# Recurrent attention with a gated feed-forward on eight cores: products summed in one bank with times on the partitions

## Chip, cores and metric

The kernel runs on the eight NeuronCores of one Trainium2 chip. Every core takes one of eight sequences (512 times by 128 channels) and the same weights; the cores do not talk to each other. The metric is the device time of the slowest core in microseconds (us). Engines are named as in the profile: PE (TensorE matmuls) and PEld (its weight loads), DVE (VectorE), ACT (ScalarE), POOL (GpSimd), SP (the queue that issues most DMAs).

## What is computed

The reference, cut to what matters (sums run over 512 times; H*D = 1024 channels in 16 heads):

```
xn  = layernorm(x)
k   = exp(10i * (xn @ Wk));  v = xn @ Wv
rot = exp(i * t * freqs)
out = cumsum(v*rot)*conj(rot)*g_pos + cumsum(v*conj(roll(k,1)))*k*g_assoc   # real parts, / sqrt(t+1)
s   = out @ Wo
h   = gelu(rms_norm(xn) @ ternary(w_up));  g = silu(rms_norm(h) @ ternary(w_down))
return x + s*g
```

## The kernel before

The 1024 channels are handled in eight chunks of 128 (`CB`, index c), with channels on the partitions and 512 times along the free axis; a time is 4l + r, and even and odd r are kept apart (EVEN, ODD). Semaphores order five hand-written engine programs; each engine runs its own in order, so an instruction that waits holds up all that stand behind it on that engine.

**Start.** PE multiplies zeros (`warm_up`, L671) until the normalised input `xn` is there, then transposes it. Weights and transposed input are split in two fp32r parts, high and low, and a product takes three matmuls of 512 columns: high by high, high by low, low by high (`split_product`, L675). `k_low` (DVE) and `v_low` (POOL) make the low parts of the weights in three pieces: chunk 0, chunks 1 to 3, chunks 4 to 7.

**A chunk, association.** PE `keys(c)`; ACT `whole(c)` rounds the turns, DVE `fraction(c)` takes their fraction, ACT `key_trig(c)` gives cosine and sine (three instructions). PE `values(c)`; DVE `bind_even`, `bind_odd`, `scan_assoc`, `sum_odd`; POOL `probe_assoc`, `sum_probed`; PE `project_assoc(c)`: the output weights `wo` stationary, 512 times moving, summed into bank `ps_proj` with output channels on the partitions. At the end ACT copies that bank to `projT`, and `back(r)` transposes it onto the output tiles.

**A chunk, position.** PE `value_sums(p)`; ACT `outer_scaled(p)`; DVE `chunk_weights`, `bind_pos`, `scan_pos`; POOL `turn_back`, `y_sum`; PE `project_parts(p)` with weights that ACT scales in `part_weights(p)` (four instructions): four products of 128 columns, channels on the partitions. POSITION_AT says in which chunk p runs: chunks 3 and 5 run two of them (3 and 4; 6 and 7), chunks 6 and 7 none.

**Feed-forward.** Its steps are spread over the chunks: ternary weights in chunks 2 and 3, `up`/`hidden` (PE, ACT gelu) in 3, `h_back`/`copy_h` (transposes) in 4, `down` in 5, silu last.

**Tail.** After `values(7)` PE runs `project_assoc(5)`, `project_parts(6)` and `(7)`, then `project_lags` (products of the input with the lag weights, 15 matmuls), `back`, `spread` (position sums, transposed onto the output), and `assoc_onto_out` for chunks 6 and 7. DVE gates the even times as soon as they are complete, then the odd ones.

Of the kernel before, what the change touches and what calls it, by code (L numbers as in the profile page):

```python
# [7 lines left out]
ALU = mybir.AluOpType  # L8
# [14 lines left out]
R = 4  # L23
# [7 lines left out]
WARMERS = 24  # L31
# [5 lines left out]
ROUND = 1.5 * 2.0 ** 23  # L37
# [52 lines left out]
def build(nc, x, params, w_k, w_v, w_v_t, w_o, w_up_t, w_down_t, out):  # L90
    ctx = ExitStack()
    with ctx:
# [48 lines left out]
        turn_m, turn_r = sb("turn_m", [P, 2, T]), sb("turn_r", [P, 2, T])  # L141
# [8 lines left out]
        projT = sb("projT", [P, T])  # L150
        parts = sb("parts", [P, 4, NL])
# [4 lines left out]
        ps_k, ps_v, ps_pd, ps_share, ps_proj, ps_parts = bank[0:6]  # L156
# [21 lines left out]
        s_k, s_m, s_r, s_abs, s_sin, s_trig = (sem(n) for n in ("k_done", "turn_m_done", "turn_r_done", "abs_done", "sin_done", "trig_done"))  # L178
# [38 lines left out]
        def _(sp):  # L217
# [12 lines left out]
            for e in (EVEN, ODD):  # L230
                sp.wait_ge(s_fin, e + 1)
                sp.dma_start(out_t[:, e, :, :], parity(res, e)).then_inc(s_store, 16)
# [3 lines left out]
        def _(pool):  # L236
            def v_low(n):
                pool.wait_ge(s_wvhi, (1, 1, 2)[n])
                nc.gpsimd.tensor_tensor(piece(wv[1], n), piece(wv_in, n), piece(wv[0], n).bitcast(F32), ALU.subtract).then_inc(s_wvlo, 1)
# [30 lines left out]
            def input_rms():  # L270
# [6 lines left out]
                nc.gpsimd.tensor_tensor(rms, rms, rms_eps, ALU.add).then_inc(s_q, 1)  # L277
                pool.wait_ge(s_q, 3)
# [18 lines left out]
            input_rms()  # L297
            v_low(0)
# [5 lines left out]
            for c in range(CB - 1):  # L304
# [5 lines left out]
                if c == 0:  # L310
                    v_low(2)
# [5 lines left out]
        def _(dve):  # L317
            def fraction(c):
                dve.wait_ge(s_m, c + 1)
# [147 lines left out]
            for c in range(CB):  # L467
# [23 lines left out]
                if c == 0:  # L491
                    k_low(2)
# [11 lines left out]
            dve.wait_ge(s_gate, R)  # L504
            for e in (EVEN, ODD):
                dve.wait_ge(s_out, e + 1)
                nc.vector.tensor_tensor(parity(res, e), ps_out[e], parity(gt, e), ALU.mult).then_inc(s_res, 1)
                dve.wait_ge(s_res, e + 1)
                nc.vector.tensor_tensor(parity(res, e), parity(res, e), parity(xt, e), ALU.add).then_inc(s_fin, 1)

        @block.scalar
        def _(act):
# [24 lines left out]
            def whole(c):  # L537
                act.wait_ge(s_k, c + 1)
                need(act, s_r, c - 1)
                nc.scalar.activation(turn_m[:, c % 2, :], ps_k, ACT.Identity, bias=ROUND).then_inc(s_m, 1)  # L540

            def key_trig(c):
# [5 lines left out]
                nc.scalar.activation(trig[:, n, SIN, :], turn_r[:, c % 2, :], ACT.Sin, scale=-SIN_SCALE).then_inc(s_sin, 1)  # L548
# [71 lines left out]
            for c in range(CB):  # L620
# [6 lines left out]
                for p in POSITION_AT[c][1:]:  # L627
                    outer_scaled(p)
# [6 lines left out]
                if c == 2:  # L635
                    rotor_abs(2)
# [21 lines left out]
                if c + 1 < CB:  # L658
                    part_weights(c + 1)
                if c == 6:  # L660
                    act.wait_ge(s_hroot, 1)
                    nc.scalar.activation(h_rms[:, 2, :], h_rms[:, 1, :], ACT.Identity, bias=RMS_EPS).then_inc(s_heps, 1)
                    act.wait_ge(s_passoc, CB - 2)
                    nc.scalar.copy(projT[:, :], ps_proj).then_inc(s_projT, 1)
                    act.wait_ge(s_parts, CB)
                    nc.scalar.copy(parts[:, :, :].rearrange("p a l -> p (a l)"), ps_parts).then_inc(s_copied, 1)
# [3 lines left out]
        def _(pe):  # L670
# [28 lines left out]
            def project_parts(c):  # L699
                pe.wait_ge(s_y, 2 * (c + 1))  # L700
                pe.wait_ge(s_wpart, 4 * (c + 1))
                for n in range(4):
                    last = nc.tensor.matmul(ps_parts[:, n * NL:(n + 1) * NL], w_part[:, c, n, :], y[:, c % NY, n // 2, :],  # L703
                                            start=(c == 0 and n == 0), stop=(c == CB - 1), skip_group_check=True)
                last.then_inc(s_parts, 1)

            def project_assoc(c):
                pe.wait_ge(s_asummed, c + 1)
                nc.tensor.matmul(ps_proj, wo[:, c, :], assoc[:, c % NP, COS, :, :].rearrange("p e l -> p (e l)"),  # L709
                                 start=(c == 0), stop=(c == CB - 3), skip_group_check=True).then_inc(s_passoc, 1)  # L710
# [157 lines left out]
```

## Time and profile before

| what | value |
|---|---|
| median of 3 runs | 82.98 us (82.42 to 83.07) |
| profiled execution | 83.27 us |
| its slowest core (4): span | 81.5 us |
| the other cores' spans | 79.5 to 81.3 us |
| PE / PEld / DVE busy | 66.2 / 47.5 / 63.9 us |
| ACT / POOL busy | 55.1 / 59.2 us |

No engine is busy all the time: PE stands at 81% of the span and DVE at 78%. The busy shares are averages over stages, so they say little; what counts is, stage by stage, which engine ran without a gap and which wait ended last. Starts are us from the start of the span of core 4. A matmul's shown time overlaps the next one's, so the spacing of starts, or the chain of work that ended last, gives what a row of them takes. An fp32 product shows as two matmul records, so eight records are four products.

### The profile page before, as it was taken

What the parts mean: (1) busy time and instruction counts of PE and PEld (TensorE: products, weight loads), DVE (VectorE), ACT (ScalarE), POOL (GpSimd) and SP (SyncE); (2) the same over time, 40 slices, a digit from 0 to 9 for tenths busy, and PEclk for the clock granted to TensorE, in tenths of its full rate; (3) what the DMA queues carried; (4) which work ended last, traced back from release to release, by engine and by line L of the source; (5) the groups of instructions that cost most, each with busy time, mean ns of one, the idle gap of its engine ahead of it and who ended that gap; (6) DMA issues with size and microseconds to landing.
All of it is one profiled execution on the core that took longest, in us unless ns stands there. A gap on an engine that the chain in (4) does not pass through costs nothing.

```text
span 81.5 us, 1165 instructions; the slowest of 8 cores (79.5 to 81.5 us)
## 1 busy us (share of the span) xinstructions
PE 66.2 (81%) x321; PEld 47.5 (58%) x321; DVE 63.9 (78%) x142; ACT 55.1 (68%) x137; POOL 59.2 (73%) x66
## 2 busy tenths in 40 slices
PE   3999889489995990899472998979868999999920
PEld 1333467247661760748421884759727987999910
DVE  2299088899999989997998899895929799993160
ACT  4314279479994799993892449998899997690000
POOL 6748345996999789979926999899489789990000
PEclk9999999999999999957999579999999999999999
DMA  1368999400000000000000000000000000000003
GB/s 17 120 115 277 225 230 300 140 0 0 0 4 0 0 0 4 8 0 0 0 0 0 0 0 4 0 0 0 0 0 8 0 4 0 0 0 0 0 26 103
DMA packets 4166, 3.23 MB, mean 40 GB/s; under 512 B 320, under 2 KB 3392, under 8 KB 4160
## 3 DMA queue, kind: packets, MB, share of 16 engines
q1 hardware_dynamic: 4016, 3.15, 14.7%
q8 instruction: 2, 0.03, 0.2%
q14 instruction: 4, 0.03, 0.1%
q10 hardware_dynamic: 144, 0.02, 0.1%
HBM read 2.90 MB, written 0.26 MB: 39 GB/s over the span
## 4 chain that ended last, share of the span: by engine, by line
PE 41%; DVE 30%; ACT 16%; issue 8%; DVEq 1%; ACTq 0%
PE psum L673 10%; PE psum L682 10%; PE psum L703 8%; DVE assoc L368 4%; DVE turn_r L321 4%; DVE psum L361 4%; PE psum L709 3%; ACT w_part L563 3%; ACT h L579 3%; DVE assoc L353 3%; DVE assoc L372 3%; PE psum L768 2%; PE psum L762 2%; PE psum L727 2%; ACT outer L556 2%
## 5 line engine op out<-in xcount | busy, mean ns | idle before, releaser
L262 POOL TENSOR_TENSOR assoc<-assoc,trig 128x1024 f32<-128x1024 f32 x7 | 16.6, 2372 | 6.1 <-DVE assoc L372 6.1
L703 PEld LDWEIGHTS psum<-y,w_part 128*128 128x128 f32 x64 | 10.0, 227 | 3.5 <-issue 2.5
L250 POOL TENSOR_TENSOR turned<-pos_s,rot 128x512 f32<-128x512 f32 x8 | 10.7, 1336 | 0.9 <-DVE pos_s L347 0.8
L703 PE MATMUL psum<-y,w_part 128*128 128x128 f32 x64 | 10.0, 311 | 0.6 <-ACT w_part L563 0.6
L368 DVE TENSOR_TENSOR_SCAN assoc<-psum,assoc 128x255 f32<-128x255 f32 x16 | 10.1, 670 | 0.0
L563 ACT ACTIVATE w_part<-wo,coef 128x128 f32<-128x128 f32 x32 | 10.1, 395 | 0.0
L268 POOL TENSOR_TENSOR assoc<-assoc 128x512 f32<-128x512 f32 x7 | 9.4, 1336 | 0.5
L673 PE MATMUL psum<-warm_pe 128*128 128x512 bf16 x24 | 8.2, 521 | 1.2 <-DVE warm_pe L426 1.2
L331 DVE SCALAR_TENSOR_TENSOR psum<-psum,rot,outer 128x128 f32<-128x128 f32 x16 | 4.9, 354 | 3.2 <-ACT outer L556 2.2
L682 PE MATMUL psum<-xpd_hi,wv_hi 128*128 128x512 f32 x8 | 4.6, 575 | 3.5 <-DVE psum L331 3.1
L682 PE MATMUL psum<-xnT_hi,wv_hi 128*128 128x512 f32 x8 | 3.8, 479 | 4.3 <-DVE psum L361 4.2
L709 PE MATMUL psum<-assoc,wo 128*128 128x512 f32 x12 | 7.0, 670 | 0.0
L556 ACT ACTIVATE outer<-psum,rot 128x128 f32<-128x128 f32 x16 | 4.9, 363 | 2.6 <-PE psum L682 2.6
L321 DVE SCALAR_TENSOR_TENSOR turn_r<-turn_m,psum 128x512 f32<-128x512 f32 x8 | 5.4, 678 | 1.3 <-ACT turn_m L540 1.3
L673 PEld LDWEIGHTS psum<-warm_pe 128*128 128x128 bf16 x24 | 3.0, 128 | 5.9 <-issue 3.8
L361 DVE SCALAR_TENSOR_TENSOR psum<-psum,par,trig 128x512 f32<-128x512 f32 x8 | 6.0, 753 | 0.4
L353 DVE SCALAR_TENSOR_TENSOR assoc<-psum,par,trig 128x510 f32<-128x510 f32 x8 | 5.9, 740 | 0.5 <-ACT trig L550 0.5
L243 POOL TENSOR_TENSOR w_lag<-wo,coef 128x1536 f32<-128x1536 f32 x2 | 5.5, 2766 | 1.0 <-DVE coef L399 1.0
L540 ACT ACTIVATE turn_m<-psum 128x512 f32<-128x512 f32 x8 | 4.7, 583 | 2.1 <-PE psum L682 2.1
L372 DVE TENSOR_TENSOR assoc<-psum,assoc 128x512 f32<-128x512 f32 x8 | 5.5, 690 | 0.2
L716 PE MATMUL psum<-w_lag,wvt 128*128 128x384 f32 x16 | 5.5, 485 | 0.0
L547 ACT ACTIVATE trig<-turn_r 128x512 f32<-128x512 f32 x7 | 4.4, 624 | 1.4 <-DVE turn_r L321 1.4
(134 smaller groups left out, 172.0 us busy)
## 6 DMA issues: line engine op xcount, KB each, us to landing
wk_in<-w_k_dram SPq DMA_DIRECT2D x2, 256.0 KB, 6.0
wv_in<-w_v_dram SPq DMA_DIRECT2D x2, 256.0 KB, 5.5
wo<-w_o_dram SPq DMA_DIRECT2D x1, 512.0 KB, 7.1
wvt<-w_v_t_dram SPq DMA_DIRECT2D x1, 512.0 KB, 8.3
xt<-x_dram SPq DMA_DIRECT2D x1, 256.0 KB, 2.8
wu_in<-w_up_t_dram SPq DMA_DIRECT2D x1, 256.0 KB, 7.0
wd_in<-w_down_t_dram SPq DMA_DIRECT2D x1, 256.0 KB, 7.3
out_dram<-res SPq DMA_DIRECT2D x2, 128.0 KB, 2.3
```

The costliest lines, as they stand in the source:

```text
L250: nc.gpsimd.tensor_tensor(turned[:, :, :, :], pos_s[:, c % 2, :, :].unsqueeze(2).broadcast_to((P, 2, 2, NL)), chunk_rotors(c).unsqueeze(1) ...
L262: nc.gpsimd.tensor_tensor(rows, rows, trig[:, c % NT, :, :], ALU.mult).then_inc(s_aprobe, 1)
L268: nc.gpsimd.tensor_tensor(rows[:, COS, :], rows[:, COS, :], rows[:, SIN, :], ALU.add).then_inc(s_asummed, 1)
L321: nc.vector.scalar_tensor_tensor(turn_r[:, c % 2, :], turn_m[:, c % 2, :], ROUND, ps_k, ALU.subtract, ALU.subtract).then_inc(s_r, 1)
L353: nc.vector.scalar_tensor_tensor(assoc[:, c % NP, :, EVEN, 1:L], ps_v[:, 1:L].unsqueeze(1).broadcast_to((P, 2, L - 1)), gate_assoc[:, c:c ...
L361: nc.vector.scalar_tensor_tensor(ps_assoc, ps_v[:, L:T].unsqueeze(1).broadcast_to((P, 2, L)), gate_assoc[:, c:c + 1], trig[:, c % NT, :, 0 ...
L368: nc.vector.tensor_tensor_scan(row, ps_assoc[:, j, 0:L - 1], row, 0.0, ALU.add, ALU.add).then_inc(s_ascan, 1)
L563: nc.scalar.mul(w_part[:, c, n, :], wo[:, c, :], coef[:, c, n:n + 1]).then_inc(s_wpart, 1)
L673: nc.tensor.matmul(ps_k, warm_pe[:, 0:P], warm_pe[:, :], start=True, stop=True)
L682: last = nc.tensor.matmul(out, w[w_part][:, c * P:(c + 1) * P], data[x_part][:, :], start=(n == 0), stop=(n == 2))
L703: last = nc.tensor.matmul(ps_parts[:, n * NL:(n + 1) * NL], w_part[:, c, n, :], y[:, c % NY, n // 2, :], start=(c == 0 and n == 0), stop=( ...
L709: nc.tensor.matmul(ps_proj, wo[:, c, :], assoc[:, c % NP, COS, :, :].rearrange("p e l -> p (e l)"), start=(c == 0), stop=(c == CB - 3), sk ...
```

## The change

1. Sixteen zero products at the start instead of 24.
2. The fraction of the turns is made from an int32 rounding (`turn_n`), with the scale applied at ACT and DVE instead of in the weights. The instructions keep their number and shape. `k_low` becomes a plain difference and moves from DVE to POOL: pieces 0 and 1 among POOL's work at the start, piece 2 at the end of chunk 0, and `v_low(2)` from there to the end of chunk 1.
3. `project_assoc` and `project_parts` swap operands: the data are stationary and the weights move, so sums come out with times on the partitions. A chunk's association is four products of 128 columns instead of one of 512, straight into the bank of the result, `ps_total`; `project_parts` is two products of 256 columns instead of four of 128. `projT`, its copy and `back` go.
4. `project_lags` moves from after the last chunk's parts to chunk 5, ahead of `down`, with nine matmuls of 128, 256 and 384 columns instead of fifteen. One semaphore count now releases the gating of even and odd times together.
5. PE's order in chunks 1 to 5: `project_parts` of the chunk before now stands ahead of `value_sums`; in chunk 3, `up(0)` and `up(1)` go ahead of both, `up(2)` and `up(3)` after one `value_sums` each.
6. ACT: `part_weights(3)` and `(4)` move into chunk 2, ahead of the rotor and ternary work; in chunk 3 `hidden(2)` comes between the two `outer_scaled`.

```diff
-WARMERS = 24
+WARMERS = 16
@@ POOL
+            def k_low(n):
+                pool.wait_ge(s_wkhi, n + 1)
+                nc.gpsimd.tensor_tensor(piece(wk[1], n), piece(wk_in, n), piece(wk[0], n).bitcast(F32), ALU.subtract).then_inc(s_wklo, 1)
...
             input_rms()
+            k_low(1)
             v_low(0)
...
                 if c == 0:
+                    k_low(2)
+                if c == 1:
                     v_low(2)
@@ DVE
-                nc.vector.scalar_tensor_tensor(turn_r[:, c % 2, :], turn_m[:, c % 2, :], ROUND, ps_k,
-                                               ALU.subtract, ALU.subtract).then_inc(s_r, 1)
+                nc.vector.scalar_tensor_tensor(turn_r[:, c % 2, :], ps_k, TURNS, turn_n[:, c % 2, :],
+                                               ALU.mult, ALU.subtract).then_inc(s_r, 1)
...
-                    k_low(2)
                     rotor_r(1)
...
+            dve.wait_ge(s_out, 1)
             for e in (EVEN, ODD):
-                dve.wait_ge(s_out, e + 1)
@@ ACT
                 if c == 2:
+                    part_weights(3)
+                    part_weights(4)
                     rotor_abs(2)
...
                     hidden(1)
+                    outer_scaled(POSITION_AT[3][1])
+                    hidden(2)
                     outer_scaled(POSITION_AT[4][0])
-                    hidden(2)
...
-                if c + 1 < CB:
+                if c + 1 in (1, 2, 5, 6, 7):
                     part_weights(c + 1)
...
-                    act.wait_ge(s_passoc, CB - 2)
-                    nc.scalar.copy(projT[:, :], ps_proj).then_inc(s_projT, 1)
@@ PE
-                for n in range(4):
-                    last = nc.tensor.matmul(ps_parts[:, n * NL:(n + 1) * NL], w_part[:, c, n, :], y[:, c % NY, n // 2, :],
+                for side in range(2):
+                    last = nc.tensor.matmul(ps_parts[:, side * 2 * DM:(side + 1) * 2 * DM], y[:, c % NY, side, :], w_part[:, c, 2 * side:2 * side + 2, :].rearrange("p n m -> p (n m)"),
...
-                for e, later, tiles, lags in ((EVEN, 3, slice(0, 2), slice(0, 3, 2)), (EVEN, 2, slice(0, 1), slice(1, 2)), (EVEN, 1, slice(0, 1), slice(2, 3)),
-                                              (ODD, 3, slice(0, 1), slice(1, 2)), (ODD, 2, slice(0, 1), slice(2, 3))):
+                for later in range(1, R):
...
                 if c == 5:
+                    project_lags()
                     down()
-                if c == 6:
-                    project_lags()
-            pe.wait_ge(s_projT, 1)
-            for r in range(R):
-                back(r)
             pe.wait_ge(s_copied, 1)
             for r in range(R):
                 spread(r)
-            pe.wait_ge(s_asummed, CB - 1)
-            for e in (EVEN, ODD):
-                assoc_onto_out(CB - 2, e, assoc[:, (CB - 2) % NP, :, e, :], 1)
             pe.wait_ge(s_last, 1)
-            assoc_onto_out(CB - 1, EVEN, last, 2).then_inc(s_out, 1)
+            project_assoc(CB - 1, EVEN, last, 2)
+            project_summed(CB - 2)
```

In the orders below a row is source line, instruction, output and inputs, shape, and how many of them stand in a row. First PE from `values(6)` (chunk 5) on, before: `w_part` is `project_parts`, `xpd` is `value_sums(7)`, `wd` is `down`, L709 is `project_assoc`.

```order
L709 MATMUL psum<-assoc,wo 128x512
L682 MATMUL psum<-xpd_hi,wv_hi 128x512
L682 MATMUL psum<-xpd_lo,wv_hi 128x512
L682 MATMUL psum<-xpd_hi,wv_lo 128x512
L703 MATMUL psum<-y,w_part 128x128 x4
L752 MATMUL psum<-wd,hT 128x128 x16
L682 MATMUL psum<-xnT_hi,wv_hi 128x512
```

The same place after the change: `lag` is `project_lags`, L759 is `down`.

```order
L712 MATMUL psum<-wo,assoc 128x128 x4
L704 MATMUL psum<-w_part,y 128x256 x2
L682 MATMUL psum<-xpd_hi,wv_hi 128x512
L682 MATMUL psum<-xpd_lo,wv_hi 128x512
L682 MATMUL psum<-xpd_hi,wv_lo 128x512
L734 MATMUL psum<-lag_hi,xnT_hi 128x128
L734 MATMUL psum<-lag_hi,xnT_lo 128x128
L734 MATMUL psum<-lag_lo,xnT_hi 128x128
L734 MATMUL psum<-lag_hi,xnT_hi 128x256
L734 MATMUL psum<-lag_hi,xnT_lo 128x256
L734 MATMUL psum<-lag_lo,xnT_hi 128x256
L734 MATMUL psum<-lag_hi,xnT_hi 128x384
```

`value_sums(7)` now stands behind `project_parts(5)`, and the lag products stand ahead of `down` and of `values(7)`.

ACT from `whole(5)` (chunk 2) to the first step of `key_trig(5)` (chunk 3), before: `rot` rows are the rotors of the third group, `psum<-wu_in` and `psum<-wd_in` the signs of the ternary weights, `outer` is `outer_scaled(3)`.

```order
L540 ACTIVATE turn_m<-psum 128x512
L521 ACTIVATE rot<-rot_r 128x384
L525 ACTIVATE rot<-rot_r 128x384
L527 ACTIVATE rot<-rot 128x384
L575 ACTIVATE psum<-wu_in 128x512
L575 ACTIVATE psum<-wd_in 128x512
L556 ACTIVATE outer<-psum,rot 128x128 x2
L563 ACTIVATE w_part<-wo,coef 128x128 x4
L547 ACTIVATE trig<-turn_r 128x512
```

The same place after the change.

```order
L538 ACTIVATE turn_n<-psum 128x512
L561 ACTIVATE w_part<-wo,coef 128x128 x8
L519 ACTIVATE rot<-rot_r 128x384
L523 ACTIVATE rot<-rot_r 128x384
L525 ACTIVATE rot<-rot 128x384
L573 ACTIVATE psum<-wu_in 128x512
L573 ACTIVATE psum<-wd_in 128x512
L554 ACTIVATE outer<-psum,rot 128x128 x2
L545 ACTIVATE trig<-turn_r 128x512
```

Eight `part_weights` instructions now stand ahead of the signs; four have left the place after `outer_scaled(3)`, and four more the place after the last `hidden`.

## Rows read from the trace of the kernel before

**Rows 1.** Timeline, start: start us, us, instruction, count [idle before <-releaser]
```profile
1.24 8.18 PE L673 MATMUL psum<-warm_pe 128*128 128x512 bf16 x24 [1.24 <-DVE warm_pe L426]
...
6.24 1.11 DVE L447 TENSOR_SCALAR xn<-xt,mean_var,small 128x128 f32<-128x128 f32 x4
...
7.09 1.83 PEld L673 LDWEIGHTS psum<-warm_pe 128*128 128x128 bf16 x9 [0.18 <-issue]
...
7.89 1.01 POOL L279 TENSOR_TENSOR small<-small 128x4 f32<-128x4 f32 x1
```

**Rows 2.** Groups by form, low parts on DVE and POOL: busy us, mean ns
```profile
L376 DVE SCALAR_TENSOR_TENSOR wk_lo<-wk_in,wk_hi 128x512 fp32r<-128x512 f32 x1 | 1.6, 1618 | 0.0
...
L239 POOL TENSOR_TENSOR wv_lo<-wv_in,wv_hi 128x384 fp32r<-128x384 f32 x1 | 1.0, 1008 | 0.0
```

**Rows 3.** Timeline, DVE and POOL around the end of chunk 0
```profile
22.77 0.40 DVE L347 TENSOR_TENSOR_SCAN pos_s<-psum,prod 128x128 f32<-128x128 f32 x1
...
24.10 1.73 POOL L250 TENSOR_TENSOR turned<-pos_s,rot 128x512 f32<-128x512 f32 x1
...
24.62 1.01 DVE L413 TENSOR_TENSOR rot_r<-psum,rot_n 128x384 f32<-128x384 f32 x2
...
26.73 1.30 POOL L239 TENSOR_TENSOR wv_lo<-wv_in,wv_hi 128x512 fp32r<-128x512 f32 x1
```

**Rows 4.** Timeline, ACT and PE in chunks 1 to 3
```profile
28.49 0.57 ACT L540 ACTIVATE turn_m<-psum 128x512 f32<-128x512 f32 x1
...
32.30 1.28 ACT L563 ACTIVATE w_part<-wo,coef 128x128 f32<-128x128 f32 x4
...
32.86 0.50 PE L682 MATMUL psum<-xnT_hi,wv_hi 128*128 128x512 f32 x1 [2.23 <-DVE psum L361]
...
36.75 0.60 ACT L575 ACTIVATE psum<-wu_in 128x512 f32<-128x512 f32 x1
```

**Rows 5.** Timeline, chunks 3 to 5
```profile
41.52 1.26 DVE L368 TENSOR_TENSOR_SCAN assoc<-psum,assoc 128x255 f32<-128x255 f32 x2
...
46.66 0.62 DVE L331 SCALAR_TENSOR_TENSOR psum<-psum,rot,outer 128x128 f32<-128x128 f32 x2 [0.26 <-ACT outer L556]
...
50.96 0.39 PE L682 MATMUL psum<-xnT_hi,wv_hi 128*128 128x512 f32 x1
...
54.84 1.13 PE L703 MATMUL psum<-y,w_part 128*128 128x128 f32 x8 [0.58 <-ACT w_part L563]
...
56.77 0.69 DVE L321 SCALAR_TENSOR_TENSOR turn_r<-turn_m,psum 128x512 f32<-128x512 f32 x1 [0.91 <-ACT turn_m L540]
```

**Rows 6.** Timeline, chunk 5
```profile
60.78 0.62 DVE L331 SCALAR_TENSOR_TENSOR psum<-psum,rot,outer 128x128 f32<-128x128 f32 x2 [1.43 <-ACT outer L556]
...
63.04 3.65 PEld L752 LDWEIGHTS psum<-wd,hT 128*128 128x128 f32 x32
...
66.18 0.76 DVE L361 SCALAR_TENSOR_TENSOR psum<-psum,par,trig 128x512 f32<-128x512 f32 x1
```

**Rows 7.** Chain of waits that ended last, the tail: start us, us, what
```profile
67.00 0.96 PE psum L682 x3
67.96 0.86 PE psum L709 x2
68.81 1.78 PE psum L703 x16
70.60 1.73 PE psum L727 x15
72.33 0.99 PE psum L756 x8
73.33 1.79 PE psum L762 x16
75.11 1.90 PE psum L768 x16
```

**Rows 8.** Stretches: length, busy us per engine, granted clock, DMA share, GB/s
```profile
14.40:25.60 11.20, 9.60 (x34) 5.70 (x32) 10.85 (x20) 9.41 (x24) 10.34 (x5) 1.00 0.07 22
...
32.00:38.90 6.90, 5.87 (x21) 4.33 (x21) 6.05 (x14) 5.34 (x14) 6.16 (x6) 0.75 0.01 2
```

More of the change, by code:

```diff
@@ L277, in input_rms @@
                 nc.gpsimd.tensor_tensor(rms, rms, rms_eps, ALU.add).then_inc(s_q, 1)
+                k_low(0)
                 pool.wait_ge(s_q, 3)
@@ L530, in k_high @@
                 act.wait_ge(s_wk[n // 2], 16)
-                nc.scalar.activation(piece(wk[0], n), piece(wk_in, n), ACT.Copy, scale=TURNS).then_inc(s_wkhi, 1)
+                nc.scalar.copy(piece(wk[0], n), piece(wk_in, n)).then_inc(s_wkhi, 1)
             def v_high(n):
@@ L627, in _ @@
                 for p in POSITION_AT[c][1:]:
-                    outer_scaled(p)
+                    if c != 3:
+                        outer_scaled(p)
                 if c == 1:
@@ L721, in project_lags @@
                 pe.wait_ge(s_laglo, 1)
-                pe.wait_ge(s_r, CB)
-                pe.wait_ge(s_hT, R)
-                for e, later, tiles, lags in ((EVEN, 3, slice(0, 2), slice(0, 3, 2)), (EVEN, 2, slice(0, 1), slice(1, 2)), (EVEN, 1, slice(0, 1), slice(2, 3)),
-                                              (ODD, 3, slice(0, 1), slice(1, 2)), (ODD, 2, slice(0, 1), slice(2, 3))):
+                for later in range(1, R):
                     for w_side, x_side in ((0, 0), (0, 1), (1, 0)):
-                        nc.tensor.matmul(ps_out[e][:, tiles, :], of_time(xnT[x_side], later), lag[w_side][:, lags, :],
-                                         start=(later == 3 and w_side == x_side), stop=False, skip_group_check=True)
+                        nc.tensor.matmul(ps_out[:, 0:later, :], of_time(xnT[x_side], later), lag[w_side][:, 3 - later:3, :],
+                                         start=False, stop=False, skip_group_check=True)
             def up(r):
@@ L753, in down @@
                 last.then_inc(s_down, 1)
-            def back(r):
-                nc.tensor.matmul(ps_out[r % 2][:, r // 2, :], of_time(projT[:, :], r), ident, start=False, stop=False, skip_group_check=True)
             def spread(r):
@@ L761, in spread @@
                 for part, sign_ in ((far, ident), (2 + far, ident if r > 1 else neg_ident)):
-                    nc.tensor.matmul(ps_out[r % 2][:, r // 2, :], parts[:, part, :], sign_, start=False, stop=False, skip_group_check=True)
-            def assoc_onto_out(c, e, rows, terms):
-                for a in range(2):
-                    for j in range(terms):
-                        last_product = nc.tensor.matmul(ps_out[e][:, a, :], rows[:, j, :].rearrange("p (l a) -> p a l", a=2)[:, a, :], wo[:, c, :],
-                                                        start=False, stop=(j == SIN), skip_group_check=True)
-                return last_product
+                    nc.tensor.matmul(ps_out[:, r, :], sign_, parts[:, part, :], start=False, stop=False, skip_group_check=True)
             def sums_of_tiles(a):
@@ L805, in _ @@
                 if 0 < c < CB - 1:
-                    project_assoc(c - 1)
-                for p in POSITION_AT[c][1:]:
-                    value_sums(p)
+                    project_summed(c - 1)
+                if c == 2:
+                    pe.wait_ge(s_wabs, 2)
+                    nc.tensor.matmul(ps_ff[1][:, 0:2], ones[:, :], wabs[:, :], start=True, stop=True).then_inc(s_wsum, 1)
+                if c == 3:
+                    up(0)
+                    up(1)
                 if c:
@@ L811, in _ @@
                         project_parts(p)
+                for p in POSITION_AT[c][1:]:
+                    value_sums(p)
+                if c == 3:
+                    up(2)
                 if c + 1 < CB and POSITION_AT[c + 1]:
@@ L815, in _ @@
                     lag_products(1).then_inc(s_lag, 1)
-                if c == 2:
-                    pe.wait_ge(s_wabs, 2)
-                    nc.tensor.matmul(ps_ff[1][:, 0:2], ones[:, :], wabs[:, :], start=True, stop=True).then_inc(s_wsum, 1)
                 if c == 3:
-                    for r in range(R):
-                        up(r)
+                    up(3)
                 if c == 4:
@@ L825, in _ @@
                 if c == 5:
+                    project_lags()
                     down()
-                if c == 6:
-                    project_lags()
-            pe.wait_ge(s_projT, 1)
-            for r in range(R):
-                back(r)
             pe.wait_ge(s_copied, 1)
```

55 lines of the change are left out of this document (27 added, 28 removed).

## Prediction

> **What bounds the kernel now.** I read the page first (no engine above 81% of the span), then the timeline of each engine chunk by chunk, then the chain of waits for the tail. Four things limit one after the other.
>
> At the start PE multiplies zeros until 9.42 us, while the normalised input is there at 6.24 + 1.11 = 7.35 [rows 1]: everything up to the first bound chunk hangs on the last zero product. From about 14.5 to 33 DVE is the limit: busy 10.85 of 11.20 us in the stretch from 14.4 to 25.6, the rest being short gaps and one conflict with POOL [rows 3, 8]. From chunk 3 to chunk 5 DVE waits for ACT and, through ACT, for PE: 0.26 us before `chunk_weights(4)`, 0.91 before `fraction(7)`, 1.43 before `chunk_weights(6)` [rows 5, 6]. From `values(7)` at 67.00 on PE runs without a gap to 77.01; DVE's last four instructions and the store follow [rows 7].
>
> I follow each of these edges through the change, as the shift (before minus after) of one instruction per stage. Semaphore delays are those of the rows, because a shift carries them along.
>
> **Start: 1.70 us.** Weight loads of the last nine zero products stand 1.83 us apart from first to last end, 0.21 each, twice as dense as before them; the first fifteen, up to 7.09, took 0.43 each [rows 1]. Eight of the dense ones go: 8 x 0.213 = 1.70, and PE ends at 7.72, still behind the input's 7.35. `k_low(0)` and `(1)` on POOL replace two DVE instructions that were not on this path. POOL has no row of a lone 128x128 difference; from 1.01 for 384 columns [rows 2] I bound it by a third of that and the whole. It starts at about 7.8, when POOL's short rms steps end (the next row is at 7.89 [rows 1]), and ends by 8.8 at the latest; the product that needs it moves from 11.2 to 9.5. `k_low(1)` and `v_low(0)` end by about 11.7; PE then waits up to 0.6 us in `values(0)`, which is not needed before 12.8. I take zero; should that cover fail the price is 0.6.
>
> **End of chunk 0: 1.45 us more.** DVE ends `scan_pos(0)` at 22.77 + 0.40 and starts `rotor_r` at 24.62; between lies `k_low(2)`, 1.62 us long [rows 2, 3]. Without it DVE is 1.70 + 1.45 = 3.15 ahead.
>
> **Chunks 1 and 2: part of that is lost on ACT.** `k_low(2)` now runs on POOL behind `turn_back(0)` (24.10 - 1.70 = 22.40, then 1.3 to 1.73, two sums of 0.45, then 1.30 as `v_low(2)` took [rows 3]): done at 25.9 to 26.3. `keys(4)` waits for it on PE, and `whole(4)` on ACT can start at about 26.4 instead of 28.49 [rows 4]: shift 2.1, no longer 3.15. From 28.49 to 37.35, the end of the first sign, ACT had no gap [rows 4]: 8.86 us. `part_weights(3)` and `(4)` add 2 x 1.17 ahead of it (four instructions are 1.28 less the overlap with the next [rows 4]). So that sign ends at 26.4 + 8.86 + 2.34 = 37.6, slightly later than before. Before, though, DVE was held behind the second sign by a slow PE: in the stretch from 32.0 to 38.9 the granted clock was 0.75 (part of it at 1.2 GHz, the rest at 2.4), after PE had stood idle for 2.23 us [rows 4, 8]. Now the second sign follows at once, ends at 38.15, the ternary weights need two steps of about 0.66, and `scan_assoc(3)` starts at about 39.0 instead of 41.52 [rows 5]: shift 2.5. At `chunk_weights(4)` most of the 0.26 wait goes too, since `hidden(0)` and `(1)` no longer stand on late products: shift 2.65, at 44.0.
>
> **Chunk 4.** `part_weights(4)` no longer stands between the table load and `key_trig(6)`, so `whole(7)` is done at about 50 and `fraction(7)`, due at 53.1, does not wait: 0.91 gained, shift 3.55. PE began `values(5)` only after the last `up`; the row at 50.96 is the first of it, back to back with them [rows 5]. Now `up(3)` is over at 45.8 and `values(5)` follows DVE's `bind_odd(4)` at about 46.95, a shift of 3.8; the wait of 0.58 for `w_part` [rows 5] is gone as well, so the transposes of h and all that ACT does with them move by some 4.7. `outer_scaled(6)` stands at the end of them; `chunk_weights(6)` moves from 60.78 to about 55.9, where DVE arrives too: shift 4.9.
>
> **Chunk 5: 1.1 us given back.** `project_parts(5)` now stands ahead of `value_sums(7)` and needs `part_weights(5)`, which ACT makes only after `outer_scaled(6)`: 55.8 + 1.2 = 57.0. PE waits 1.6 us, then 0.9 for the parts and 0.7 for the sums: 58.65. ACT has `key_trig(7)` until 58.55, so DVE loses only 0.1 to 0.2. PE loses more: nine lag products (fifteen took 1.73, 0.117 each whether 128 or 256 columns [rows 7]; the three of 384 columns by their columns 0.16) are 1.2 us, `down` is 3.65 [rows 6], and `values(7)` can start at 58.65 + 1.2 + 3.65 = 63.5. DVE would have had `bind_odd(6)` ready at about 62.2 (66.18 - 4.7 + 0.75 [rows 6]). Shift of `values(7)`: 67.00 - 63.5 = 3.5.
>
> **Tail: 1.2 us.** Before: 10.1 us from `values(7)` until DVE may gate the even times [rows 7]. After: 0.96 + 0.94 + 1.71 for values, association and parts, 0.65 for ACT's copy of the parts, which the lag products hid before and nothing hides now, 1.79 for `spread`, and three groups of four products, 3 x 0.94, since DVE now waits for odd times too. Sum 8.9; gone are 1.73 + 0.99, paid are 0.65 and 0.94. The 0.94 is read from `assoc_onto_out` (eight such products 1.90 [rows 7]); `project_assoc` as one product of 512 columns was 0.86 [rows 7], so the finer cut costs 0.08 a chunk.
>
> The Trainium skill speaks against that cut ("TensorE: Matmul & The Clock Gate", Back-to-back issue gap): it gives about 81 ns for a matmul of 128 columns and 131 ns for one of 512 in a real stream, so four small ones would be 2.5 times one large one, an estimate of 1.25 us more a chunk and 3.8 us more in the sum. The rows of this trace have this very shape and decide.
>
> **Sum.** 3.5 + 1.2 = 4.7 us: 83.27 - 4.7 = 78.6. I add 0.45 for a stretch at 1.2 GHz: PE still stands idle twice for over a microsecond around chunks 3 and 4, and at half clock `value_sums(5)`, `up(3)` and half of `values(5)` cost that much on the path. Profiled time to median is 0.29 less. **78.7 us.**
>
> **Rivals.**
> *The waits of chunks 4 and 5 stay.* For it: ACT carries 2.34 us more in chunk 2, and DVE, ACT and PE meet within 0.2 us several times in this sum. Then 2.65 holds from `chunk_weights(4)` to `outer_scaled(7)`, the lag products push `values(7)` back 0.9, the tail gives 1.2: 2.95, 80.3 us.
> *The clock falls in the tail.* PE idles 1.6 us before `project_parts(5)`, and from there to the end it is the path. The row for it: the mean of 0.75 in the stretch that holds the idle 2.23 us [rows 4, 8]. A stretch of 3.3 us at half clock costs 1.65: 80.3 us. The Trainium skill (same page, HAM oscillation) names idle gaps of PE as what brings the lower clock; the trace agrees, with its 0.75.
> *The lag products are hidden after all*, because PE reaches `value_sums(7)` earlier than ACT lets me think: 1.2 us better, 77.5.
> *Slower than before.* Sixteen zero products reach only 0.6 us beyond the rise at 7.09. If PE then falls back to 1.2 GHz through the first chunks, its 9.60 us of work in the 11.20 from 14.4 to 25.6 [rows 8] becomes 19.2, 8 us more than the stretch holds: 86.6. It decides once more than half of that stretch runs slowly. Against it: the first fifteen products are the same, and the gaps that follow are no longer than before.
> *The finer cut is dear.* Where weight loads are not hidden, each costs what those of `down` are spaced by, 3.65 / 32 = 0.114 us [rows 6]; eight loads a chunk on three chunks of the path are 2.7 us: 81.4. Against it stand the eight products in 1.90 us [rows 7], loads included. The Trainium skill's issue gap, named above, is this rival's rule; the trace does not bear it out.
>
> **Chances.** Forecast (77.8 to 79.6) 0.60; waits stay 0.17; clock in the tail 0.10; hidden lags 0.06; slower 0.03; finer cut 0.01; several small misses that leave no difference 0.03. A measurement of this kernel tells about 1% from no change: faster 0.93, same 0.04, slower 0.03. The range takes in the first four with the unknown prices (0.6 of a late POOL piece, 1.65 of the clock): 76.9 to 81.0.
>
> **What would show it.** `keys(0)` at about 8.7; no DVE instruction between `scan_pos(0)` and `rotor_r`; `keys(4)` waiting on POOL; ternary weights waiting for the first sign instead of the threshold; no wait before `fraction(7)`; PE waiting before `project_parts(5)` for `w_part`; `values(7)` starting right behind `down` near 63.5; a gap of 0.65 before `spread`. A time above 81 would mean that the clock or ACT in chunk 2 costs far more than these rows say.

## The result, and the profile after

| | before | after |
|---|---|---|
| median, us | 82.92 (82.42 to 83.07, 4 runs) | 80.46 (79.81 to 80.66, 4 runs) |
| ratio | | 0.970 [0.963, 0.977] |
| profiled execution, us | 83.27 | 80.65 |
| its slowest core, us | 81.5 (core 4) | 78.9 (core 7) |
| its fastest core, us | 79.5 | 77.3 |

The change makes the kernel 2.5 us faster. The forecast was 78.7 us in a range of 76.9 to 81.0: the time lies in the range, 1.8 us above the forecast and outside the 77.8 to 79.6 that had a chance of 0.60. The cores after the change, each with its span and mean granted clock:

```profile
core 0: 78.9 us, clock 0.951
...
core 2: 77.3 us, clock 0.994
...
core 5: 77.3 us, clock 0.995
...
core 7: 78.9 us, clock 0.952
```

All eight cores run the same instructions, but they lie 1.6 us apart, and the slowest are those with the lowest clock. Core 7 is the one that the page shows; its first lines and its clock row:

```profile
PE 62.6 (79%) x303; PEld 47.1 (60%) x303; DVE 61.9 (78%) x139; ACT 54.7 (69%) x136; POOL 60.7 (77%) x69
...
PEclk9999999999999999999579995699999999999998
```

Two dips, near 39 and near 49 us. Core 2 has no dip in either place. Set beside each other, core 7 and core 2 say what the granted clock does and what the change does.

The timeline of core 7 at the places of the prediction, from the start to chunk 4 (start us, us, instruction, count, idle time before it and its releaser):

```profile
1.24 6.20 PE L673 MATMUL psum<-warm_pe 128*128 128x512 bf16 x16 [1.24 <-DVE warm_pe L427]
...
8.42 0.50 PE L682 MATMUL psum<-xnT_hi,wk_hi 128*128 128x512 f32 x1 [0.54 <-ACT xnT_hi L605]
...
21.45 0.99 DVE L414 TENSOR_TENSOR rot_r<-psum,rot_n 128x384 f32<-128x384 f32 x2
...
24.66 1.28 POOL L237 TENSOR_TENSOR wk_lo<-wk_in,wk_hi 128x512 fp32r<-128x512 f32 x1
...
25.99 0.50 PE L682 MATMUL psum<-xnT_hi,wk_lo 128*128 128x512 f32 x1 [1.05 <-POOL wk_lo L237]
...
37.84 0.75 DVE L392 SCALAR_TENSOR_TENSOR wu<-h,wthr,psum 128x512 fp32r<-128x512 f32 x1 [0.99 <-ACT psum L573]
...
47.17 0.58 PE L682 MATMUL psum<-xnT_hi,wv_hi 128*128 128x512 f32 x1 [0.90 <-DVE psum L367]
...
53.30 0.68 DVE L327 SCALAR_TENSOR_TENSOR turn_r<-psum,turn_n 128x512 f32<-128x512 f32 x1
...
57.85 0.62 DVE L337 SCALAR_TENSOR_TENSOR psum<-psum,rot,outer 128x128 f32<-128x128 f32 x2 [1.97 <-ACT outer L554]
...
59.06 1.10 PE L704 MATMUL psum<-w_part,y 128*128 128x256 f32 x4 [1.43 <-ACT w_part L561]
```

Against [rows 1, 3 to 6]: `rotor_r` comes 3.17 us earlier and nothing stands ahead of it; `keys(4)` waits for POOL's `wk_lo`; the ternary weights wait for the first sign; the 0.91 us before `fraction(7)` are gone; PE waits for `w_part` before `project_parts(5)`. Only `chunk_weights(6)` is out of line: it waits 1.97 us on core 7, where 55.9 was forecast and 60.78 stood before. The chain of waits of core 7 (start us, us, what) shows what came ahead of it:

```profile
46.36 0.77 DVE psum L367
47.17 2.71 PE psum L682 x6
49.88 1.43 PE psum L712 x8
...
57.24 0.52 ACT outer L554 x2
57.76 1.16 ACT w_part L561 x4
59.06 1.10 PE psum L704 x4
60.16 0.69 PE psum L682 x3
60.85 1.24 PE psum L734 x9
62.10 3.57 PE psum L759 x32
65.67 0.69 PE psum L682 x3
66.36 0.93 PE psum L712 x8
67.30 1.74 PE psum L704 x8
69.06 0.59 ACT parts L666
69.70 2.05 PE psum L766 x16
71.75 2.84 PE psum L712 x24
74.69 0.44 DVE res L505
```

The same two steps on core 2, and its last instruction of the kind that ends both chains:

```profile
47.13 1.65 PE psum L682 x6
48.78 0.93 PE psum L712 x8
...
73.07 0.43 DVE res L505
```

Both cores start `values(5)` and `keys(7)` (L682, six products) within 0.04 us of each other. Core 7 takes 2.71 us for them and 1.43 for the association of chunk 4, core 2 takes 1.65 and 0.93: (2.71 - 1.65) + (1.43 - 0.93) = 1.56. The first gating of the result stands 74.69 - 73.07 = 1.62 later, the span is 1.6 longer. So the slowest core loses nearly all that it loses in this one place (core 0 as much: 2.89 us for the six products). Not every lag is like this. Cores 1 and 3 take 1.65 and 1.67 us there, but start `values(5)` 0.5 and 0.9 us later than core 2 (47.59 and 47.99); on core 3 `keys(0)` was late already, at 9.12 against 8.21. The stretches on either side of it (length; busy us of PE, PEld, DVE, ACT, POOL; granted clock), core 7, then core 2:

```profile
44.40:47.17 2.77, 1.42 (x6) 0.87 (x6) 2.60 (x8) 1.42 (x5) 2.67 (x4) 1.00 0.00 0
47.17:51.30 4.13, 4.13 (x15) 3.59 (x16) 3.89 (x8) 3.43 (x6) 3.58 (x4) 0.59 0.01 2
```

```profile
47.17:51.30 4.13, 4.13 (x23) 3.68 (x24) 3.89 (x9) 3.40 (x6) 3.62 (x4) 1.00 0.01 2
```

A mean of 0.59 where 0.50 would be 1.2 GHz throughout: most of the stretch runs at the lower of the two levels on core 7, none of it on core 2. Ahead of it PE had stood idle on both cores, 1.21 us before `value_sums(5)` and 0.90 before `values(5)`. The Trainium skill ("TensorE: Matmul & The Clock Gate", HAM oscillation) names idle gaps of PE, waits for a DMA longer than these, as what throttles the clock, so that the work behind them starts cold; core 7's trace agrees in kind, with its 0.59 behind shorter gaps, but core 2's equal gaps were not answered so. The first dip (37.40 to 40.80, mean clock 0.53 on core 7) costs nothing: DVE was waiting for ACT's sign when it began, and `values(5)` starts at the same time on both cores.

In some executions the cores of one die (four cores) ran longer at a lower clock than those of the other, undisturbed one; these are left out of times and ratios, as are runs over 1.5% above the fastest of their kernel, so that experiments 2, 3 and the second half of 9 have no ratio and are read from a single execution or from the undisturbed die.

### The profile page after: what moved, and what is told of

Its sections match the earlier page's. It is cut to its first block, busy times and chain, and to the rows that moved or that the text cites. A ratio compares the mean times of both kernels' runs of the same rounds, so it can differ in the third digit from the quotient of the medians.

```text
span 78.9 us, 1127 instructions; the slowest of 8 cores (77.3 to 78.9 us)
## 1 busy us (share of the span) xinstructions
PE 62.6 (79%) x303; PEld 47.1 (60%) x303; DVE 61.9 (78%) x139; ACT 54.7 (69%) x136; POOL 60.7 (77%) x69
## 3 DMA queue, kind: packets, MB, share of 16 engines
q1 hardware_dynamic: 4016, 3.15, 14.3%
## 4 chain that ended last, share of the span: by engine, by line
PE 39%; ACT 21%; DVE 20%; POOL 9%; issue 7%; DVEq 0%; ACTq 0%
PE psum L682 8%; PE psum L673 8%; PE psum L712 7%; ACT w_part L561 6%; PE psum L704 6%; PE psum L759 5%; POOL assoc L264 3%; DVE assoc L374 3%; PE psum L766 3%; DVE turn_r L327 2%; ACT turn_n L538 2%; DVE psum L367 2%; DVE assoc L378 2%; POOL assoc L270 2%; ACT trig L548 2%
## 5 line engine op out<-in xcount | busy, mean ns | idle before, releaser
L252 POOL TENSOR_TENSOR turned<-pos_s,rot 128x512 f32<-128x512 f32 x8 | 10.2, 1280 | 2.3 <-DVE pos_s L353 1.8
L712 PEld LDWEIGHTS psum<-wo,assoc 128*128 128x128 f32 x64 | 10.1, 227 | 0.7
L374 DVE TENSOR_TENSOR_SCAN assoc<-psum,assoc 128x255 f32<-128x255 f32 x16 | 10.1, 672 | 0.0
L712 PE MATMUL psum<-wo,assoc 128*128 128x128 f32 x64 | 10.0, 310 | 0.0
L704 PE MATMUL psum<-w_part,y 128*128 128x256 f32 x32 | 8.0, 384 | 1.4 <-ACT w_part L561 1.4
L682 PE MATMUL psum<-xnT_hi,wv_hi 128*128 128x512 f32 x8 | 4.2, 523 | 3.9 <-DVE psum L367 3.9
L673 PE MATMUL psum<-warm_pe 128*128 128x512 bf16 x16 | 6.2, 574 | 1.2 <-DVE warm_pe L427 1.2
L704 PEld LDWEIGHTS psum<-w_part,y 128*128 128x128 f32 x32 | 5.7, 190 | 2.2 <-issue 1.6
L538 ACT ACTIVATE turn_n<-psum 128x512 int32<-128x512 f32 x8 | 4.7, 590 | 3.2 <-PE psum L682 3.2
L327 DVE SCALAR_TENSOR_TENSOR turn_r<-psum,turn_n 128x512 f32<-128x512 f32 x8 | 5.5, 682 | 1.1 <-ACT turn_n L538 1.1
L682 PE MATMUL psum<-xpd_hi,wv_hi 128*128 128x512 f32 x8 | 4.5, 562 | 1.6 <-DVE psum L337 1.2
L682 PE MATMUL psum<-xnT_hi,wk_hi 128*128 128x512 f32 x8 | 3.8, 480 | 1.9 <-DVE turn_r L327 1.4
```

The source lines that it names most:

```text
L252: nc.gpsimd.tensor_tensor(turned[:, :, :, :], pos_s[:, c % 2, :, :].unsqueeze(2).broadcast_to((P, 2, 2, NL)), chunk_rotors(c).unsqueeze(1) ...
L327: nc.vector.scalar_tensor_tensor(turn_r[:, c % 2, :], ps_k, TURNS, turn_n[:, c % 2, :], ALU.mult, ALU.subtract).then_inc(s_r, 1)
L374: nc.vector.tensor_tensor_scan(row, ps_assoc[:, j, 0:L - 1], row, 0.0, ALU.add, ALU.add).then_inc(s_ascan, 1)
L673: nc.tensor.matmul(ps_k, warm_pe[:, 0:P], warm_pe[:, :], start=True, stop=True)
L682: last = nc.tensor.matmul(out, w[w_part][:, c * P:(c + 1) * P], data[x_part][:, :], start=(n == 0), stop=(n == 2))
L704: last = nc.tensor.matmul(ps_parts[:, side * 2 * DM:(side + 1) * 2 * DM], y[:, c % NY, side, :], w_part[:, c, 2 * side:2 * side + 2, :].re ...
```

## Experiments

Theory A: the edits do what was read from the rows, and the missing time is the slow clock behind PE's idle time, on the path of the slowest cores only. Its rivals differ from run to run and stand in the expectations. Runs of one set shared a chip; "cores" are the spans of the profiled execution. All edits below are made to the changed kernel.

**1. Fill PE's idle time with products of zeros.** They go into the open sum of the result, to which they add nothing.

```diff
+    nc.tensor.matmul(ps_total, warm_pe[:, 0:P], warm_pe[:, :], start=False, stop=False, skip_group_check=True)
...
 for c in range(CB):
+    if c in (3, 4):
+        zeros(7 if c == 3 else 3)
...
     if c == 3: up(2)
+               zeros(5)
```

> The changed kernel with zero products (zeros times zeros, added to the result bank, so they change no sum) in three idle stretches of PE: seven before values(4), five after up(2), three before values(5). Theory A (the missing part of the forecast is the clock: the slowest cores run values(5), keys(7) and the association products of chunk 4 at 1.2 GHz after PE idled): all cores keep a granted clock of 0.99 or more, the spread of core spans falls from 1.6 to below 0.8 us, about 1.5 us faster than the changed kernel: 78.9. Rival B (the missing part is ACT's chain up to outer_scaled(6), the clock only goes along with it): 80.3 to 80.7, no change.

79.60 us (79.51 to 79.78), ratio 0.958 [0.956, 0.961]; the cores lie at 77.3 to 77.8, 0.5 apart instead of 1.6. The granted clock around `values(5)`, core 4 of this run:

```profile
44.40:47.20 2.80, 2.68 (x12) 1.19 (x9) 2.52 (x7) 1.46 (x4) 2.72 (x4) 1.00 0.00 0
47.20:51.30 4.10, 3.88 (x22) 3.40 (x22) 3.86 (x8) 3.71 (x7) 3.52 (x5) 1.00 0.01 2
```

PE does 1.2 us more work ahead of the stretch and 1.00 is granted in it. Each of the eight cores takes 1.64 to 1.68 us for `values(5)` and `keys(7)`. Fifteen products that compute nothing make the kernel 0.9 us faster (80.46 to 79.60); by the slowest core it is 1.1 (78.9 to 77.8). That is theory A, though 1.5 us and clocks of 0.99 had been expected, and 0.976 to 1.000 came. What remained is a dip on five cores at 15.6 to 19.5 us (mean clocks of 0.56 to 0.61), which none had in the changed kernel's profile. It costs some 0.3 us: `values(4)` starts 28.3 to 28.4 us after `keys(0)` on these five, 27.9 to 28.1 on the other three.

**2. Only the eight later products** (none ahead of `values(4)`):

```diff
-    if c in (3, 4):
-        zeros(7 if c == 3 else 3)
+    if c == 4:
+        zeros(3)
```

> The filled kernel without the seven zero products before values(4): only the five after up(2) and the three before values(5) are left. Theory A (the slow stretch that costs time is the one that follows the two idle stretches of chunk 3): as fast as the filled kernel, ratio 0.958; the other slow stretch, around 37 us, comes back and costs nothing. Rival B (the long idle stretch before values(4) is what starts it): as the changed kernel, ratio 0.97.

One execution counts: 79.69 us, cores 77.3 to 78.0. `values(5)` and `keys(7)` take 1.65 to 1.67 on all eight cores, as with all fifteen. The dip at 37.4 us came back on four of them (0.52 to 0.56) and left these products alone, as expected. It speaks for the place, but one execution gives no interval.

**3. The changed kernel once more,** on the chip of that set.

> The changed kernel unaltered, beside the others on the same chip. Theory A (the clock differs from core to core and from execution to execution): ratio near 0.97, core spans from 77.3 to 79, every core above 78 us with a granted clock below 0.98. Rival B (the difference to the filled kernel came from another chip): ratio 0.958.

No ratio. The undisturbed die's cores had 77.4, 77.5, 77.6 and 78.1 us in the profiled execution, the other's up to 79.3 at a clock of 0.927. Over the six executions the slowest core of the undisturbed die had 78.0 to 79.1 us; in the four of experiment 2, on the same chip, 77.7 to 78.0. So the gain of the zero products is not that of another chip.

**4. 24 zero products at the start again.**

```diff
-WARMERS = 16
+WARMERS = 24
```

> The changed kernel with 24 zero products at the start again. Theory A (all up to the first bound chunk hangs on the last zero product): 1.7 us slower than the changed kernel, 82.1 to 82.3. Rival B (the start is not what sets the later stages, ACT or DVE make it good): less than 0.5 slower, below 81.0.

81.02 us (80.91 to 81.15), ratio 0.975 [0.973, 0.977]: 0.4 us slower by the ratios, not 1.7, so the rival won. Two cores of the profiled execution show why, core 0 first:

```profile
1.25 8.10 PE psum L673 x24
...
49.03 1.66 PE psum L682 x6
```

```profile
1.24 6.79 PE psum L673 x24
...
47.72 1.68 PE psum L682 x6
```

Core 0 (79.2 us) starts `values(5)` 1.90 later than core 2 of the changed kernel, so the start is worth what was forecast; core 2 here, whose 24 products took 6.79 instead of 8.10, is 1.3 ahead of it. But neither ran slowly at `values(5)`: the cost of the start came with the loss of the dip's cost. To hold the clock still, the edit has to be made to the filled kernel:

> The kernel with zero products in PE's idle stretches (so that the clock does not fall on the path) and 24 zero products at the start. Theory A (the start is worth 1.7 us on any core, and was masked in the maximum over cores because the slow clock fell elsewhere): 1.6 to 1.8 slower than the filled kernel with 16, 81.3. Rival B (something behind the start makes it good): 0.4 slower, 80.0, as without the fill.

81.07 us (80.74 to 81.18), ratio 0.975 [0.971, 0.979], against 0.958 for experiment 1: 0.0168 x 83 = 1.4 us. For the start 1.70 had been forecast.

**5. `k_low(2)` ahead of POOL's first loop,** so that `keys(4)` doesn't wait for it.

```diff
 lag_weights(1)
+k_low(2)
 for c in range(CB - 1):
...
-    if c == 0:
-        k_low(2)
```

> The changed kernel with k_low(2) on POOL ahead of probe_assoc(0) instead of at the end of chunk 0. Theory A (keys(4) waits for it 1.05 us, whole(4) on ACT is late by 1.10, and ACT's chain to the ternary signs is what sets chunk 3): whole(4), sign, scan_assoc(3) and all behind about 1.0 us earlier: 79.4. Rival B (DVE or PE take over within chunk 2 or 3): at most 0.3 faster.

80.84 us (80.75 and 80.93), ratio 0.973 [0.970, 0.976]: no faster. The cores of the profiled execution lie at 76.1 to 79.2, though. Two of them at `values(5)`, core 3 (clock 1.000, 76.2 us) and core 1 (0.928, 79.2 us):

```profile
46.01 1.65 PE psum L681 x6
47.66 0.93 PE psum L711 x8
```

```profile
47.61 2.93 PE psum L681 x6
50.54 1.08 PE psum L711 x8
```

Three cores at full clock gained 1.1 us (77.3 to 76.2), and two others lost it twice: 1.6 before 47 us, with a mean clock of 0.63 from 15.6 to 19.4 us on core 1 against 1.00 on core 3, and 1.43 at `values(5)` (the numbers are core 1's). With the zero products:

> The filled kernel with k_low(2) on POOL ahead of probe_assoc(0). Theory A (its place at the end of chunk 0 costs about 1.1 us on ACT's chain, which the slow clock hid in the run without the fill): 1.0 to 1.2 faster than the filled kernel, 78.5. Rival B (no effect but on the cores that happened to be undisturbed): within 0.2 of it, 79.6.

78.63 us (78.32 to 79.46), ratio 0.950 [0.940, 0.959], cores 76.3 to 76.9 against 77.3 to 77.8. The cores gain 1.0, the ratio 0.7 with wide intervals. The 1.05 us that PE waits for POOL was therefore on the path, as the prediction had it; the same edit showed nothing until the clock was held.

**6. `k_low(2)` back on DVE** (filled kernel), with `v_low(2)` at POOL's old place.

```diff
 # POOL
 if c == 0:
-    k_low(2)
-if c == 1:
     v_low(2)
 # DVE
+k_low(2)
 rotor_r(1)
```

> The filled kernel with k_low(2) on DVE in chunk 0 again (and v_low(2) at the end of chunk 0). Theory A (the 1.45 us that DVE gained were given back at once, since keys(4) then waits for POOL): whole(4) only 0.3 later than in the filled kernel, 0.2 to 0.5 slower, ratio 0.961 to 0.964. Rival B (DVE's 1.45 us reach the end): 1.45 slower, ratio 0.976.

Two executions, 79.75 and 80.15 us, ratio 0.962 [0.958, 0.967], against 0.958: about 0.3 us slower, though the intervals touch. On seven cores `rotor_r` starts some 1.5 us later than in the filled kernel (22.85 to 23.33 against 21.42 to 21.73), but `whole(4)` only 0.1 to 0.3 later. Taking `k_low` off DVE won 1.45 us there, and most of it was given back at `keys(4)`, as forecast (3.15 became 2.1). The instruction itself, beside POOL's work, on core 6 and then on core 5:

```profile
21.43 1.27 POOL L270 TENSOR_TENSOR assoc<-assoc 128x512 f32<-128x512 f32 x1
21.65 1.60 DVE L380 TENSOR_TENSOR wk_lo<-wk_in,wk_hi 128x512 fp32r<-128x512 f32 x1
```

```profile
21.58 0.67 DVE L380 TENSOR_TENSOR wk_lo<-wk_in,wk_hi 128x512 fp32r<-128x512 f32 x1
21.68 1.69 POOL L270 TENSOR_TENSOR assoc<-assoc 128x512 f32<-128x512 f32 x1
```

On seven cores it took 1.59 to 1.61 us, as in [rows 2]; on core 5 alone, where it started ahead of POOL's sum, 0.67. So some 0.95 of the 1.62 was a wait for POOL, which the prediction took for work; but the wait comes with this place, so 1.62 was the price of it all the same.

**7. `part_weights(3)` and `(4)` back in chunk 3** (filled kernel).

```diff
-    part_weights(3)
-    part_weights(4)
...
-    if c + 1 in (1, 2, 5, 6, 7):
+    if c + 1 < CB:
         part_weights(c + 1)
```

> The filled kernel with part_weights(3) and (4) back in chunks 2 and 3, after outer_scaled(3) and after the last hidden. Theory A (the move puts 2.34 us ahead of the ternary signs, for which DVE waits 0.99 us in chunk 3, and the place in chunk 4 is free by now): about 1.0 faster than the filled kernel, 78.6. Rival B (the move pays, as the wait for w_part and the wait before fraction(7) come back): 0.5 to 1.0 slower, 80.1 to 80.6.

78.48 us (78.32 to 79.18), ratio 0.947 [0.940, 0.953], cores 76.2 to 76.8: 1.0 us faster than with the move. The ternary weights start without a wait (core 2):

```profile
36.83 0.74 DVE L392 SCALAR_TENSOR_TENSOR wu<-h,wthr,psum 128x512 fp32r<-128x512 f32 x1
37.49 0.74 DVE L392 SCALAR_TENSOR_TENSOR wd<-h,wthr,psum 128x512 f32<-128x512 f32 x1
38.15 1.26 DVE L374 TENSOR_TENSOR_SCAN assoc<-psum,assoc 128x255 f32<-128x255 f32 x2
...
52.28 0.68 DVE L327 SCALAR_TENSOR_TENSOR turn_r<-psum,turn_n 128x512 f32<-128x512 f32 x1
```

The 2.34 us in chunk 2 cost 1.0, and `fraction(7)` doesn't wait even with `part_weights(4)` back in its old place. The move was a loss that other edits covered.

**8. The lag products ahead of `project_parts(5)`,** while PE waits for `w_part`.

```diff
+if c == 5:
+    project_lags()
 if c:
     for p in POSITION_AT[c - 1]:
         project_parts(p)
...
 if c == 5:
-    project_lags()
     down()
```

> The changed kernel with the lag products one step earlier in chunk 5, ahead of project_parts(5), where PE waits 1.43 us for w_part. Theory A (they push down and values(7) back): values(7) starts earlier by about 0.85, then bound by DVE's bind_odd(6), so 79.6. Rival B (down and the lag products are hidden behind DVE where they stand): no change, 80.5.

79.73 us (79.14 to 79.97), ratio 0.958 [0.951, 0.964], against 0.970 for the changed kernel. Core 4, clock 1.000, 76.6 us against 77.3:

```profile
62.26 0.77 DVE psum L367
63.08 0.98 PE psum L682 x3
```

`values(7)` moves from 64.05 to 63.08 in the chain, 1.0 of the 1.2 us of the lag products, and then waits for DVE's `bind_odd(6)` (0.17 us). Of the 1.0, 0.7 reach the end: behind the wait the three products take 0.98 us instead of 0.70.

**9. 1, 5 and 8 together,** with `value_sums(7)` ahead of `project_parts(5)` as before the change:

```diff
 if c == 5:
+    project_lags()
+    value_sums(7)
     project_parts(5)
-    value_sums(7)
-    project_lags()
     down()
```

> The filled kernel with k_low(2) ahead of probe_assoc(0), and in chunk 5 the lag products first, then value_sums(7), then project_parts(5), then down. If the two costs add (1.1 on ACT's chain in chunk 1, 1.2 for the lag products and the order in chunk 5): 79.6 - 2.3 = 77.3. If DVE's bind_odd(6) binds values(7) earlier than I think: 77.8 to 78.2.

Two executions, 77.15 and 78.08 us, ratio 0.934 [0.926, 0.943], the best with a ratio: cores 75.0 to 75.4, some 2.4 us below experiment 1 (2.0 by the ratios), so the gains at the two waits add. With experiment 7's edit as well:

> The filled kernel with everything of the last runs together: k_low(2) ahead of probe_assoc(0), lag products first and value_sums(7) ahead of project_parts(5) in chunk 5, part_weights(3) and (4) back in chunks 2 and 3. Theory A (the place of k_low(2) and of part_weights act on the same wait, DVE's 0.99 us for the first sign in chunk 3, so they don't add): within 0.4 us of the one without part_weights back, ratio to the kernel before 0.930 to 0.937. Rival B (they add): another 1.0 us, ratio 0.922.

No ratio. The undisturbed die's cores had 74.6, 74.7, 74.8 and 75.5 us: 0.3 better than the 75.0 to 75.4 of the kernel without that edit on three of them, not 1.0. Where `k_low(2)` is early, ACT starts chunk 2 earlier and the signs no longer hold DVE (experiment 5's wait of DVE for them was 0.16 us on core 3 instead of 0.99): the two edits win the same time. That they do is read from these rows; the times without an interval only fit it.

## Why the prediction was right and where it missed

| step | before | forecast | core 7 | core 2 |
|---|---|---|---|---|
| first product of `keys(0)` | 10.39 | 8.7 | 8.42 | 8.21 |
| `rotor_r` at the end of chunk 0 | 24.62 | 21.47 | 21.45 | 21.42 |
| `whole(4)` | 28.49 | 26.4 | 26.52 | 26.50 |
| `scan_assoc(3)` | 41.52 | 39.0 | 39.16 | 39.13 |
| `chunk_weights(4)` | 46.66 | 44.0 | 44.18 | 44.15 |
| `fraction(7)` | 56.77 | 53.1 | 53.30 | 53.26 |
| `chunk_weights(6)` | 60.78 | 55.9 | 57.85 | 56.24 |
| `values(7)` | 67.00 | 63.5 | 65.43 | 63.80 |
| first gating minus `values(7)` | 10.1 | 8.9 | 9.26 | 9.27 |

The forecast was 1.8 us too low, and that the time lies in the range is in part luck: the upper end of 81.0 allows 1.65 us for a slow clock in the tail, which did not come, and a loss of nearly that size came at `values(5)`.

**The term that was mis-sized: "I add 0.45 for a stretch at 1.2 GHz".** The place was named, PE's idle time around chunks 3 and 4, but only half of `values(5)` and the work ahead of it was taken to run slowly. On core 7 the slow clock holds through `values(5)`, `keys(7)` and the association of chunk 4: 1.56 us, 1.1 more than allowed. In `value_sums(5)` and `up(3)`, which the 0.45 counted too, the clock was 1.00 on core 7. On cores 4 and 6 it fell already there (mean clocks of 0.61 and 0.63 from 44.40 to 47.20, 1.00 again from 49.00), and they lose some 0.5 and 0.6 us: 0.45 is what the dip costs where it comes early. Experiment 1 took the dip away and won 0.9 of it back.

**The tail, 0.35 short.** `spread` takes 2.05 where 1.79 was carried over from before. Before (core 4), then after (core 7):

```profile
73.16 1.95 PE L762 MATMUL psum<-signed,parts 128*128 128x128 f32 x16
```

```profile
69.70 2.05 PE L766 MATMUL psum<-parts,signed 128*128 128x128 f32 x16 [0.68 <-ACT parts L666]
```

The operands are exchanged (the data were stationary, now the signs are), but that costs nothing: behind the first the products start 0.112 us apart in both. What was missed is the price of the gap ahead of them. Before, the first product ran on behind `back`, and 0.16 us of its time lay under the end of that; now PE stands idle until the copy is done, and the first product takes 0.38 us instead of 0.28. So the uncovered copy costs 0.68 + 0.26, not 0.65. The last three groups came as worked out (2.84 against 2.82).

**Chunk 5, 0.3 short.** `chunk_weights(6)` starts 0.3 late on core 2, and with it all that follows. PE's wait before `project_parts(5)` is 1.43 (forecast 1.6), the lag products take 1.24 (1.2). DVE loses 1.06 us before `chunk_weights(7)`, not the 0.1 to 0.2 of the text; `down` hid that, until experiment 8 took the lag products away ahead of it; there `values(7)` waits for DVE.

**One gain had another cause than the text gives.** The wait before `fraction(7)` went, but not because `part_weights(4)` moved: it stays away when the move is undone (experiment 7). The move itself cost 1.0.

**The start** is 1.97 us earlier on core 7, not 1.70; 1.4 of it shows in the time (experiment 4).

**The sum.** The span without the dip was to be 81.5 - 4.7 = 76.8; core 2 has 77.3, 0.5 more: 0.35 and 0.3 by the tail and chunk 5, less 0.2 behind the first gating. The slowest has 1.6 more than that, where 0.45 stood: 0.5 + 1.1 is the 1.6 by which the profiled execution exceeds 83.27 - 4.7 + 0.45. What the exchanged operands, the shorter tail and PE's new order won is read from the rows and the table; no experiment undoes any of them alone.

**The rivals.** The waits of chunks 4 and 5 did not stay, though their 80.3 us is near the measured time: chunk 4's is gone, and on core 2 `chunk_weights(6)` waits 0.40. The clock didn't fall in the tail: `spread` and the three last groups take 2.05 and 2.84 us on cores 7 and 2 alike. The lag products were not hidden: moving them won 0.7 on a core at full clock. The start's clock did not fall back in the first chunks of the profiled execution, so the 86.6 us of that rival stayed away; but what it feared is real, and the last section has it. The finer cut is not dear: the association's four products take 0.93 us against 0.86 for one [rows 7], 0.07 a chunk. The Trainium skill's gaps between matmuls of 128 and 512 columns ("TensorE: Matmul & The Clock Gate", Back-to-back issue gap) would have made it 2.5 times; the trace does not agree for these fp32 products.

## What to carry to other kernels

Read each core, not only the slowest: the same instruction on a core at full clock and on one that was throttled separates what a change does from what the clock does, and the time shows only the worst of them. A shorter schedule opens idle time on PE and can lose its gain to the clock behind it, so hold the clock with products that add zero while testing the edits, and keep them if they pay. Undo each part of a change that won as a whole: here one part cost 1 us, and two waits that it made were worth 2.0 to 2.4, in part the same time.

## What the hardware showed that was not expected

- **The time of the first zero products differs from core to core.** 24 of them took 6.79 to 8.18 us over the cores before the change, and the first product of `keys(0)` came at 9.00 us on core 6 (span 79.5) and 10.39 on core 4 (span 81.5). Sixteen took 5.00 to 6.20, and `keys(0)` starts at 8.15 to 8.57 on seven cores and at 9.12 on core 3. Part of what the cut won is that fewer cores are late.
- **With sixteen zero products the clock sometimes falls back early.** From 15.6 to 19.5 us the mean granted clock was 0.56 to 0.64 on 23 of the 88 cores in the eleven profiles of kernels that start with sixteen (for the changed kernel itself on none of eight, and on one of eight in experiment 3), and 1.00 on all 24 cores in the three profiles of kernels that start with 24. It cost some 0.3 us in experiment 1 and 1.6 on a core of experiment 5. So the cut has a price that the profile of the changed kernel alone does not show; the number in between that avoids it was not tried.
- **Equal idle time is answered differently.** Cores 2 and 7 had the same gaps before `values(5)` (1.20 and 0.88 us, 1.21 and 0.90 us) and clocks of 1.00 and 0.59 behind them. What tells them apart stays open: core 7 had had a dip at 37.4 us and core 2 none, but in experiment 5 core 2 took 2.93 us for these products without one, and in experiment 3 cores 0, 4 and 5 had the dip at 37.4 and 1.00 from 47.2 on.
- **An instruction of DVE and one of POOL wait for each other.** `wk_lo` took 1.62 us on DVE beside POOL's sum, which had started 0.21 us ahead of it, and 0.67 on one core of experiment 6, where DVE started first by 0.10; then POOL's took 1.69 instead of 1.28. The Trainium skill ("SBUF — State Buffer", SBUF: two separate sides) describes this: a DVE instruction with two SBUF inputs and a GpSimd instruction that reads SBUF share one pair of ports, and whichever starts first keeps it for the whole instruction. These four durations agree.
